# Linear attention folded into one 256x256 map beside a graph edge sum, and a new order of TensorE's work in a step

### Which function is being tuned?

```python
qkv = (x @ w_qkv + b_qkv).reshape(B, HW, HEADS, 3 * HEADC)
...
k = _ln(k, kln_g, kln_b)
v = _ln(v, vln_g, vln_b)
kv = jnp.einsum('bhnd,bhne->bhde', k, v) / HW
out = jnp.einsum('bhnd,bhde->bhne', q, kv)
...
ret = out + bias
h = jax.nn.gelu(ret @ w1 + b1, approximate=False)
return h @ w2 + b2 + bias
```

### What does the change do?

The mixture of the first layer no longer computes q, q kv, and (q kv + x) w1 for each tile. Early in the edge sum wq is transposed (in place, through PSUM); after kv is known, kv is transposed, kv w1 and wq kv w1 are formed, and the result is added to w1, the same with bq to b1. Each tile then needs only x times the new w1, ahead of the gelu. The schedule's constants change with it: one tile of hidden features per iteration from iteration 71, one output tile per iteration from 89 (before: from 98, five tiles in four iterations). In both edge sums TensorE's order in an iteration changes from sums, scores, share, transposes to share, scores, sums, transposes.

```diff
--- before.py
+++ after.py
@@ -741,11 +741,11 @@
                     ins.then_inc(turned, 1)
 
                 for i in range(STEPS + 3):
+                    side.tensor(pe, i)
+                    if valid(i - 1):
+                        scores(i - 1)
                     if valid(i - 3):
                         sums(i - 3)
-                    if valid(i - 1):
-                        scores(i - 1)
-                    side.tensor(pe, i)
                     if valid(i):
                         turn(i)
 
...
@@ -1550,7 +1551,8 @@
     W = 129
     KEYS = 4
     CLOSE = KEYS + 57
-    QUERIES = KEYS + 59
+    FOLD = CLOSE + 4
+    HIDDEN = FOLD + 6
     BENT = 15
     GATES = 119
 
@@ -1569,16 +1571,17 @@
         self.mu = sb("mu", [128, HEADS, 2])
         self.sums = sb("sums", [128, 2, KD])
         self.wide = sb("wide", [128, KD, 128])
-        self.left = sb("left", [128, KD, 128])
-        self.right = sb("right", [128, KD, 128])
-        self.qT = sb("qT", [128, 2, KD, P])
-        self.ret = sb("ret", [128, 2, KD, P])
+        pair = sb("pair", [128, 2, KD, 128])
+        self.left, self.right = pair[:, 0, :, :], pair[:, 1, :, :]
+        self.kvT = self.wide
+        self.after = pair[:, :, :, :].rearrange("p a k n -> p a (k n)")
         (self.zeroed, self.centred, self.split, self.made, self.biased, self.squared, self.reduced, self.rooted, self.chain,
-         self.normed, self.summed, self.widened, self.spread, self.mixer, self.queried, self.qkept, self.mixed, self.returned,
+         self.normed, self.summed, self.widened, self.spread, self.mixer, self.qturned, self.qkept, self.flipped, self.flat,
+         self.joined, self.jkept, self.mapped, self.ready,
          self.hidden, self.hkept, self.bent, self.out, self.added, self.gturned, self.gkept) = [
             c.sem("mix0_" + n) for n in ("zeroed", "centred", "split", "made", "biased", "squared", "reduced", "rooted", "chain",
-                                         "normed", "summed", "widened", "spread", "mixer", "queried", "qkept", "mixed", "returned",
-                                         "hidden", "hkept", "bent", "out", "added", "gturned", "gkept")]
+                                         "normed", "summed", "widened", "spread", "mixer", "qturned", "qkept", "flipped", "flat",
+                                         "joined", "jkept", "mapped", "ready", "hidden", "hkept", "bent", "out", "added", "gturned", "gkept")]
 
     def key(self, i, late=0):
         return due(i - late, self.KEYS, self.NUM, self.DEN)
@@ -1590,11 +1593,11 @@
         first = self.KEYS + (self.B - 1) * self.NUM // self.DEN + 5
         return due(i - late, first, self.NUM, self.DEN)
 
-    def query(self, i, late=0):
-        return due(i - late, self.QUERIES, 6, 5)
+    def hide(self, i, late=0):
+        return due(i - late, self.HIDDEN, 1, 1)
 
     def output(self, i, late=0):
-        return due(i - late, self.QUERIES + 35, 4, 5)
+        return due(i - late, self.HIDDEN + 18, 1, 1)
 
     def tensor(self, pe, i):
         m, kv, W = self.m, self.kv, self.W
@@ -1614,6 +1617,8 @@
         for t in self.key(i):
             if t == 0:
                 pe.wait_ge(self.centred, 3)
+            if t == 1:
+                pe.wait_ge(self.qkept, 1)
             if t >= 2:
                 pe.wait_ge(self.biased, t - 1)
             for k in range(KD):
@@ -1627,43 +1632,52 @@
             for k in range(KD):
                 ins = pe.matmul(m.bank[7][:, k * 128:(k + 1) * 128], self.wide[:, k, :], m.ident[:, :], start=True, stop=True)
             ins.then_inc(self.spread, 1)
-        for t in self.query(i, 4):
-            s = t % 2
-            pe.wait_ge(self.returned, t + 1)
-            if t >= 1:
-                pe.wait_ge(self.hkept, t)
-            for o in range(KD):
+        if i == 2:
+            pe.wait_ge(self.split, 1)
+            for k in range(KD):
+                for b in range(KD):
+                    at = k * D + b * 128
+                    ins = pe.transpose(m.bank[7][:, at:at + 128], m.wq[:, b, k * 128:(k + 1) * 128], m.ident[:, :])
+            ins.then_inc(self.qturned, 1)
+        if i == self.FOLD:
+            pe.wait_ge(self.mixer, 1)
+            for k in range(KD):
+                ins = pe.transpose(m.bank[7][:, k * 128:(k + 1) * 128], m.kv[:, k, :], m.ident[:, :])
+            ins.then_inc(self.flipped, 1)
+        if i == self.FOLD + 2:
+            pe.wait_ge(self.biased, NT)
+            pe.wait_ge(self.flat, 1)
+            for k in range(KD):
+                ins = pe.matmul(m.bank[4][:, k * D:(k + 1) * D], self.kvT[:, k, :], m.w1[:, k, :], start=True, stop=True)
+            ins.then_inc(self.joined, 1)
+        if i == self.FOLD + 4:
+            pe.wait_ge(self.jkept, 1)
+            for b in range(KD):
                 for k in range(KD):
-                    ins = pe.matmul(m.bank[7][:, o * 128:o * 128 + P], m.w1[:, k, o * 128:(o + 1) * 128], self.ret[:, s, k, :],
+                    pe.matmul(m.bank[7][:, b * D:(b + 1) * D], m.wq[:, k, b * 128:(b + 1) * 128], self.after[:, k, :],
+                              start=(k == 0), stop=(k == KD - 1))
+            for b in range(KD):
+                for k in range(KD):
+                    ins = pe.matmul(total[:, b:b + 1], self.after[:, k, b * 128:(b + 1) * 128], m.bq[:, k:k + 1],
                                     start=(k == 0), stop=(k == KD - 1))
-            ins.then_inc(self.hidden, 1)
-        for t in self.query(i, 2):
-            s = t % 2
-            pe.wait_ge(self.qkept, t + 1)
-            pe.wait_ge(self.mixer, 1)
-            if t >= 1:
-                pe.wait_ge(self.returned, t)
-            for k in range(KD):
-                ins = pe.matmul(total[:, k * 128:k * 128 + P], m.kv[:, k, :], self.qT[:, s, k, :], start=True, stop=True)
-            ins.then_inc(self.mixed, 1)
+            ins.then_inc(self.mapped, 1)
         for t in self.output(i):
-            pe.wait_ge(self.bent, 2)
+            pe.wait_ge(self.bent, 1 if t < self.BENT else 2)
             if t >= 2:
                 pe.wait_ge(self.added, t - 1)
             for k in range(KD):
                 ins = pe.matmul(m.bank[4 + 3 * (t % 2)][0:P, 0:D], m.xT[:, k, tile_cols(t)], m.w2[:, k, :], start=(k == 0), stop=(k == KD - 1))
             ins.then_inc(self.out, 1)
-        for t in self.query(i):
+        for t in self.hide(i):
             if t == 0:
-                pe.wait_ge(self.split, 1)
-                pe.wait_ge(self.biased, NT)
-            if t >= 1:
-                pe.wait_ge(self.qkept, t)
+                pe.wait_ge(self.ready, 2)
+            else:
+                pe.wait_ge(self.hkept, t)
             for o in range(KD):
                 for k in range(KD):
-                    ins = pe.matmul(m.bank[4][:, o * 128:o * 128 + P], m.wq[:, k, o * 128:(o + 1) * 128], m.xT[:, k, tile_cols(t)],
+                    ins = pe.matmul(total[:, o * 128:o * 128 + P], m.w1[:, k, o * 128:(o + 1) * 128], m.xT[:, k, tile_cols(t)],
                                     start=(k == 0), stop=(k == KD - 1))
-            ins.then_inc(self.queried, 1)
+            ins.then_inc(self.hidden, 1)
         for b in range(KD):
             if i == self.GATES + 3 * b:
                 pe.wait_ge(self.added, NT)
@@ -1687,19 +1701,20 @@
             if t >= 2:
                 a.wait_ge(self.reduced, t - 1)
             a.activation(sq[:, t % 2, :].rearrange("p (j n) -> p j n", j=4), self.kv[0:P, t % self.KV, :, 0:128], ACT.Square).then_inc(self.squared, 1)
-        for t in self.query(i, 1):
-            s = t % 2
-            a.wait_ge(self.queried, t + 1)
-            if t >= 2:
-                a.wait_ge(self.mixed, t - 1)
-            for k in range(KD):
-                ins = a.activation(self.qT[:, s, k, :], m.bank[4][:, k * 128:k * 128 + P], ACT.Identity, bias=m.bq[:, k:k + 1])
-            ins.then_inc(self.qkept, 1)
-        for t in self.query(i, 5):
+        if i == 3:
+            a.wait_ge(self.qturned, 1)
+            a.activation(m.wq[:, :, :].rearrange("p k n -> p (k n)"), m.bank[7][:, :], ACT.Copy).then_inc(self.qkept, 1)
+        if i == self.FOLD + 1:
+            a.wait_ge(self.flipped, 1)
+            a.activation(self.kvT[:, :, :].rearrange("p k n -> p (k n)"), m.bank[7][:, 0:D], ACT.Copy).then_inc(self.flat, 1)
+        if i == self.FOLD + 3:
+            a.wait_ge(self.joined, 1)
+            a.activation(self.after[:, :, :].rearrange("p k n -> p (k n)"), m.bank[4][:, :], ACT.Copy).then_inc(self.jkept, 1)
+        for t in self.hide(i, 1):
             a.wait_ge(self.hidden, t + 1)
-            a.activation(m.xT[:, :, tile_cols(t)], by_feature(m.bank[7]), ACT.Copy).then_inc(self.hkept, 1)
-        for late, lo, hi in ((22, 0, self.BENT), (34, self.BENT, NT)):
-            if i == self.QUERIES + late:
+            a.activation(m.xT[:, :, tile_cols(t)], by_feature(m.bank[5]), ACT.Copy).then_inc(self.hkept, 1)
```

(12 more changed lines are left out.)

### What does the profiler show before the change?

The page is one execution under the profiler, slowest core; times in us unless marked ns, Lnnn a source line. Parts: engine busy times, 40 slices in busy tenths (PEclk is TensorE's granted clock), DMA queues, the critical chain, the costliest instruction groups (busy, mean ns, idle before and its releaser), DMA issues. The chain is left out here.

```text
span 2107.0 us, 36095 instructions
## 1 busy us (share of the span) xinstructions
PE 1658.6 (79%) x9958; PEld 1391.9 (66%) x9958; DVE 1245.7 (59%) x3643; ACT 592.5 (28%) x1948; POOL 1079.7 (51%) x1066
## 2 busy tenths in 40 slices
PE   3487898799899778999256887788899863799990
PEld 2355666788675578999244666667777743689990
DVE  6466887665676672222586766667788787712213
ACT  2332222234225412333022222333222233023330
POOL 1377777777730004555003777777777721045540
PEclk9698998999999858999677888999999995599995
DMA  5433333333310255766502333333333304267667
GB/s 111 137 102 100 100 100 101 99 101 100 103 48 1 80 157 152 213 212 209 139 26 80 94 96 97 98 97 95 99 98 95 97 12 135 67 186 212 212 186 190
DMA packets 157985, 244.24 MB, mean 116 GB/s; under 512 B 53353, under 2 KB 95852, under 8 KB 157542
## 3 DMA queue, kind: packets, MB, share of 16 engines
q0 software_dynamic: 48384, 134.19, 23.0%
q1 hardware_dynamic: 107290, 106.27, 17.8%
q10 hardware_dynamic: 2124, 1.54, 0.3%
HBM read 210.48 MB, written 31.21 MB: 115 GB/s over the span
## 5 line engine op out<-in xcount | busy, mean ns | idle before, releaser
L701 POOL DMA_INDIRECT es_rows<-table,eall x784 | 835.1, 1065 | 436.8 <-issue 237.7
L780 ACT ACTIVATE es_oneT<-bank 125x512 bf16<-125x512 f32 x244 | 145.6, 597 | 614.7 <-PE bank L738 316.3
L719 PE MATMUL bank<-es_rows,es_won 128*125 x976 | 269.5, 423 | 47.0 <-DVE es_won L832 46.6
L719 PE MATMUL bank<-es_msg,es_one 128*125 128x264 f32 x976 | 268.8, 423 | 33.2 <-DVE es_msg L835 32.5
L719 PEld LDWEIGHTS bank<-es_rows,es_won 128*125 128x125 f32 x976 | 191.5, 207 | 82.1 <-issue 52.8
L1371 DVE TENSOR_TENSOR ffn_shared<-bank,ffn_b2s 128x256 f32<-128x256 f32 x112 | 47.6, 425 | 331.0 <-PE bank L1212 331.0
L719 PEld LDWEIGHTS bank<-es_msg,es_one 128*125 128x125 f32 x976 | 188.4, 203 | 76.6 <-DVE es_msg L835 44.4
L825 DVE TENSOR_TENSOR es_one<-nodes,ends 128x500 bf16 (+1 forms) x244 | 166.8, 683 | 109.0 <-issue 108.6
L1202 PE MATMUL bank<-ffn_xbT,ffn_w 128*128 128x128 f32 x1792 | 222.1, 278 | 0.0
L1245 ACT ACTIVATE ffn_shared<-bank,ffn_b1s 128x128 f32<-128x128 f32 x448 | 127.7, 368 | 334.9 <-PE bank L1202 334.9
L1202 PEld LDWEIGHTS bank<-ffn_xbT,ffn_w 128*128 128x128 f32 x1792 | 212.9, 195 | 0.1
(11 more groups left out here) (390 smaller groups left out, 2660.8 us busy)
## 6 DMA issues: line engine op xcount, KB each, us to landing
ffn_w<-in_L_ffn_W SPq DMA_DIRECT2D x112, 512.0 KB, 3.6
es_rows<-table,eall POOLq DMA_INDIRECT x784
ffn_w<-yrows SPq DMA_DIRECT2D x20, 560.0 KB
ffn_w<-in_L_ffn_W SPq DMA_DIRECT2D x2, 4096.0 KB
xrows<-acc SPq DMA_DIRECT2D x10, 560.0 KB
table<-acc SPq DMA_DIRECT2D x5, 577.5 KB
table<-acc SPq DMA_DIRECT2D x5, 564.4 KB
out_x<-xs SPq DMA_DIRECT2D x5, 560.0 KB
```

Source lines behind the costliest of these rows:

```text
L701: pool.indirect_dma_start(rows[:, q % R, w, :], None, m.table[H], bass.IndirectOffsetOnAxis(ap=m.eall[:, at:at + 1], axis=0)).then_inc(gat ...
L719: ins = pe.matmul(sum_banks[p % 2][0:P, 0:W], left, right, start=(w == 0), stop=(w == BW - 1))
L780: a.activation(oneT[:, p % 2, :], turn_bank[0:P, :], ACT.Copy).then_inc(kept, 1)
```

### How long did it take before?

| | |
|---|---|
| time, median of 3 runs | 2113.24 us (2109.73 to 2117.14) |
| the profiled execution: time, span | 2108.82 us, 2107.0 us |
| TensorE (PE) busy | 1658.6 us, 79% of the span |
| VectorE (DVE) busy | 1245.7 us, 59% |
| ScalarE (ACT) busy | 592.5 us, 28% |
| GpSimd (POOL) busy | 1079.7 us, 51% |
| gathers of both edge sums, L701 | 784, 835.1 us busy, 1065 ns mean |
| weighted sums, L719, first edge sum | 976 matmul instructions, 269.5 us, 423 ns mean |
| weighted sums, L719, second edge sum | 976, 268.8 us, 423 ns mean |
| copy of the turned matrix, L780 | 244, 145.6 us, 597 ns mean |

### Did it help?

Change in run time: +2.8%.

The changed kernel takes 2173.34 us in the median of 8 runs (2163.42 to 2181.08), beside 2113.16 us for the kernel before in the same comparison (2108.22 to 2117.14). The ratio is 1.0282, with a 95% interval of 1.0259 to 1.0304. The forecast was 2100 us, in a range of 2089 to 2112 us.

A forecast was written before the change was run, and what follows sets the result against it. GpSimd's gathers were taken to set the pace in both edge sums. From 2113 us, 12 us off for the first edge sum and 1 us for the second gave 2100 us, range 2089 to 2112.

The forecast's parts named there:

- Work taken from TensorE in mid-stage saves nothing by itself. It counts through the backlog that is still there when the last rows land.: First edge sum: gathers set the pace, so less TensorE work shortens only the backlog after the last gathered rows.
- the term, 12 us for the fold: First edge sum: less mixture work and earlier outputs move its end from near 631 us to near 619 us, 12 us less.
- the forecast's own 3.7 us a step: First edge sum before the change, late steps: TensorE takes about 3.7 us each, register loads included; gathers supply one every 3.4 us.
- the twelve sums left at 590 us: First edge sum before the change: iteration 110 is at 584.81 us, so twelve sums remain at 590 us; end near 631 us.
- The share ahead of the sums hides waits for VectorE ... I put its balance at 0 to 2 us gained: Second edge sum, same work in new order: hidden VectorE waits against a newly exposed copy wait, 0 to 2 us gained.
- A step without a share now stands for the 0.6 us copy ahead of the scores: Second edge sum, steps without mixture matmuls: TensorE waits for the 0.6 us copy before the scores.
- the forecast's strongest way to the other side: Both edge sums' tails: TensorE stands some 0.7 us in about twenty shareless steps each, the fold catches up nothing; about 2125 us.

### Why was the prediction wrong?

**The main cause.** The forecast was 2100 us, 13 us less than before; the kernel took 2173.34 us, 60 us more. The change puts the mixture's share of an iteration (the side job's matmuls that are woven into it) in front of TensorE's scores and sums. Some of its matmuls need what VectorE or ScalarE make in that same iteration, and the order before had hidden this by doing sums and scores first. In the second edge sum several products of tile t wait for what VectorE or ScalarE did for tile t - 1. The tiles start 7/5 or 9/5 iterations apart, so one or two, and where it is one, that work falls into the same iteration. In front, this wait holds scores and sums back, and VectorE then waits for those. VectorE's multiplication of the gathered rows, which frees GpSimd's slots in that stage, comes late too, and then the gathers. With the changed kernel altered in nothing but the age of the share (one iteration older), the time fell from 2173.34 to 2091.28 us (the kernel before took 2113.16 and 2108.9 us in the two comparisons) and the second edge sum from 642.8 to 587.5 us; the share's waits and GpSimd's waits for slots there were gone. In the changed kernel the share's matmuls waited 55.3 us in the second edge sum, GpSimd 58.8 us for free slots, and the stage took 52.1 us longer than before.

**"Work taken from TensorE in mid-stage saves nothing by itself. It counts through the backlog that is still there when the last rows land."** This reading of the first edge sum held, but the term, 12 us for the fold, was put too low. With the fold alone, in the old order, the kernel took 2088.33 us beside 2112.74 us, 24.4 us less, and the stage ended 21.2 us earlier; the forecast was 12 us. Both ends of that term were off by a few microseconds: the stage before ended at 636.5 us and not 631, and with the fold at 615.3 us and not 619. (With the forecast's own 3.7 us a step the twelve sums left at 590 us give 634 us and not 631; and the six matmuls per tile that the fold takes away are six of twelve, or of ten without the output's two.) The gathers' end hardly moved (the last one starts at 603.41 us before and 604.42 us with the fold), so it is the backlog behind them that went, as forecast: after 585 us in that run's trace the steps have no output tile and most follow each other every 2.4 to 2.9 us.

**"The share ahead of the sums hides waits for VectorE ... I put its balance at 0 to 2 us gained".** This is the step that failed, and it turned the sign: the order, put at a gain of 0 to 2 us for the second edge sum and at nothing for the first, cost 51.0 and 25.5 us there beside the fold alone. On the gain side it looked at one wait only, that of the sums for their weights. That wait did shrink, from 32.5 us to 5.0 us in the second edge sum. What was not asked is what the share itself waits for once nothing stands in front of it, and who waits for the sums once they stand behind it. VectorE does, twice per iteration: its addition of the sums comes second in its own iteration, ahead of the one-hot matrix and of its own part of the mixture. So TensorE's share waits for VectorE's part of the mixture, which comes behind VectorE's addition, which waits for TensorE's sums of the iteration before; these stood behind that iteration's share. The circle closes within one iteration. With the sums ahead of the share it closes within two, which is time enough for both engines to work at once. In the second edge sum the addition waited 57.7 us (1.9 us before) and the reduction of the scores 32.4 us (9.5 us before). That the circle closes in one iteration is read from the program; the run with the older share bears it out.

**"A step without a share now stands for the 0.6 us copy ahead of the scores".** This was right, and its price was given with the forecast's strongest way to the other side: some 0.7 us in each of about twenty steps of the tails, 2125 us in all. The changed kernel's late steps without a share in the first edge sum took 3.14 us, 0.69 us of it this wait; in the run with the fold alone such steps took 2.4 us. With the share put back behind the sums, so that nothing covers the copy in any step, TensorE waited 84.0 us in 122 steps of the second edge sum, 0.7 us each. That cost the second edge sum only 9.3 us and the first 39.8 us; why the first pays so much more for the same wait was not tested. With the share in front, which covers part of it, the swap is the smaller part: with the share one iteration older the first edge sum ended at 624.3 us with the scores ahead of the sums and at 615.8 us with them behind, and the second edge sum took 587.5 and 587.8 us. The swap costs 8.5 us in the first and nothing in the second.

**The balance.** Fold alone: 24.4 us gained by the medians. The order on top of the fold: 2173.34 - 2088.33 = 85 us lost, by medians of two comparisons whose kernels before agree within 0.5 us. By the traces 25.5 us of it lie in the first edge sum (640.8 - 615.3) and 51.0 us in the second (642.8 - 591.8); the traced execution of the changed kernel was 8 us faster than its median, which is most of the difference to 85. Of the 25.5 us, 16.5 us go with the share's age (640.8 - 624.3), and the other 9.0 us are the swap's. Here too the share had waited for work of the same iteration: the tiles' products with the new w1 for ScalarE's copy of the tile before, 19.3 us in all, and that wait was gone with the older share.

**What the forecast saw of the risk.** The way to the other side that it named, 2125 us, was the swap in both tails. The way that came true was not among its cases: GpSimd's rate was taken as given, because it had waited only 3.2 us for slots in the first edge sum before. A pace set by gathers holds only as long as slots come free. In the second edge sum GpSimd had waited for no slot at all before, and the order made it wait 58.8 us, all of it from 1500 us on, 360 us into the stage. That filled slots in hand covered the lost time until then is argued, not measured.

TensorE took what stood behind the waiting matmul only after it: the sums that start at 1617.83 us in the changed kernel had their weighted rows since 1611.49 us (VectorE's multiplication of 1610.27 us, 1.22 us long), and they start behind the share, whose first matmul had waited until 1613.98 us. The Trainium skill, page "PSUM — Partial Sum Buffer", section "Engine vs sequencer instructions", says that matmuls start and complete in program order and that the queues of ScalarE and VectorE are strict first in, first out; for TensorE's matmuls the trace agrees by these times.

### What carries over to other kernels?

When work is interleaved in a software pipeline over engines that each run their program in order, check for every piece that is moved ahead what its inputs wait for in the same iteration, and who waits for the pieces that it passes; a wait that vanishes at one instruction may come back larger at two others. Put the work whose inputs are surely old in front, or make the moved work one iteration older before moving it. In a stage paced by gathers, find out which engine's work frees the slots, and who waits for whom on the way to it; the order of a "hidden" engine is free only while slots still come free in time.

### What did the runs show of the hardware?

One of the share's waits was followed by a stretch at a low clock. The windows of the changed kernel around the wait of 2.09 us in front of L1914:

```profile
1611.90:1613.90 2.00, 0.00 (x0) 0.00 (x0) 1.90 (x8) 0.96 (x3) 1.70 (x2) 1.00 0.22 55
1613.90:1617.70 3.80, 3.72 (x16) 3.34 (x16) 1.74 (x3) 0.00 (x0) 3.19 (x3) 0.55 0.28 76
1617.70:1620.00 2.30, 2.30 (x16) 2.01 (x16) 0.36 (x1) 0.00 (x0) 0.00 (x1) 1.00 0.23 62
1627.00:1629.00 2.00, 2.00 (x18) 1.86 (x16) 0.15 (x1) 0.00 (x0) 1.70 (x2) 1.00 0.44 101
```

TensorE did nothing for 2 us, then ran at a granted share of 0.55 for 3.8 us, close to the lower of its two levels (1.2 and 2.4 GHz), and then at 1.00 again. The three groups of the share (L1914, L1920, L1923) took 0.97, 1.91 and 1.20 us there, and 0.60, 1.06 and 0.71 us from 1627.10 us on, at the full clock. So the low clock cost another 4.08 - 2.37 = 1.7 us there.

It does not follow every wait, and it is not new. The matmuls at 1627.10 us come right after a longer wait (2.60 us, to 1626.16 us), and the granted clock was 1.00 from 1626.15 to 1628.00 us. In the kernel before it was 0.55 from 1605.70 to 1609.50 us, after a wait of 1.42 us. Over the whole second edge sum, with the same matmuls, TensorE was busy for 563.1 us before and 569.1 us after. As an estimate from these two sums, the clock accounts for some 6 us of the 52.1 us.
